# A graph network on one core: the loop of the layers turns once per group of edges in place of once per three

**Trace summary.** How to read it: one execution, slowest core, us unless ns; L and a number is a source line. 1 busy time by engine, 2 the same in 40 slices (tenths; PEclk the granted TensorE clock), 3 DMA queues, 4 the chain that set the end, 5 groups by cost and what they waited for, 6 DMA issues and landing times.

```text
span 5015.2 us, 141200 instructions
## 1 busy us (share of the span) xinstructions
PE 4290.3 (86%) x50439; PEld 4184.1 (83%) x50440; DVE 4013.0 (80%) x7711; ACT 2713.4 (54%) x6908; POOL 3263.2 (65%) x2584
## 2 busy tenths in 40 slices
PE   3456565589999999889999998999999889989898
PEld 2455555589999999879999996999999789889896
DVE  7788887267777777778888888898888788778787
ACT  3799999267777777743333435343333443333334
POOL 0088888237777777567777762777776367667672
PEclk7777777799999999989999999999999999999998
DMA  9955555757777777578888875888888678778784
GB/s 119 312 189 189 167 192 180 228 181 248 248 248 248 249 253 249 181 243 278 272 271 271 278 257 164 274 280 266 277 285 265 196 230 270 245 252 268 247 269 135
DMA packets 665270, 1188.18 MB, mean 237 GB/s; under 512 B 152090, under 2 KB 489836, under 8 KB 664828
## 3 DMA queue, kind: packets, MB, share of 16 engines
q1 hardware_dynamic: 440796, 833.33, 52.3%
q10 hardware_dynamic: 142848, 181.89, 12.0%
q0 software_dynamic: 81184, 166.43, 10.6%
HBM read 966.87 MB, written 214.44 MB: 236 GB/s over the span
## 4 chain that ended last, share of the span: by engine, by line
PE 79%; issue 9%; DVE 4%; SPq 2%; DMA 2%; POOL 1%; ACTq 1%; ACT 1%; DVEq 0%; POOLq 0%; PEld 0%; PEldq 0%
PE ps L1715 24%; PE ps L1701 17%; PE ps L1631 12%; PE ps L1618 10%; PE ps L1725 6%; PE ps L1580 3%; PE ps L1581 3%; PE ps L1570 3%; PE ps L1768 1%; POOL unit_x L715 1%; ACTq L812 1%; DVE unit_x L1383 0%; DVE bn L1513 0%; ACTq L813 0%; PE ps L1770 0%
## 5 line engine op out<-in xcount | busy, mean ns | idle before, releaser
L715 POOL DMA_INDIRECT unit_x<-gin_rows,unit_src x1449 | 1832.5, 1265 | 707.5 <-issue 452.8
L672 POOL DMA_INDIRECT attr_by_slot<-abuf,ridx x1080 | 1371.9, 1270 | 544.3 <-issue 327.5
L926 ACT ACTIVATE sums<-sums 128x512 f32<-128x512 f32 x1512 | 832.6, 574 | 1364.2 <-DVE sums L1406 1342.1
L1715 PE MATMUL ps<-dst_hot,sums 128*128 128x128 f32 x10584 | 1545.3, 287 | 11.5 <-ACT sums L926 7.2
L1715 PEld LDWEIGHTS ps<-dst_hot,sums 128*128 128x128 f32 x10584 | 1335.9, 196 | 14.1 <-ACT sums L926 11.4
L1701 PE MATMUL ps<-x_parts,src_turned 128*128 128x128 bf16 x15876 | 1169.7, 223 | 155.5 <-issue 119.0
L1701 PEld LDWEIGHTS ps<-x_parts,src_turned 128*128 128x128 bf16 x15876 | 1046.0, 101 | 182.9 <-issue 166.0
L1406 DVE TENSOR_TENSOR sums<-ps,sums 128x512 f32<-128x512 f32 x1512 | 907.9, 619 | 324.5 <-PE ps L1701 311.5
L1398 DVE TENSOR_TENSOR dst_hot<-iota_one,dl_slot 128x896 f32<-128x896 f32 x756 | 822.5, 1088 | 0.6 <-issue 0.3
L835 ACT ACTIVATE val<-ps,val 128x128 f32<-128x128 f32 x2597 | 721.4, 377 | 179.8 <-DVE val L1249 179.8
L1631 PE MATMUL ps<-val,src_hot 128*128 128x129 f32 x5194 | 696.5, 283 | 1.4 <-DVE sums L1189 0.9
(11 more groups left out here) (242 smaller groups left out, 4137.0 us busy)
## 6 DMA issues: line engine op xcount, KB each, us to landing
sums<-attr_by_slot SPq DMA_DIRECT2D x756, 448.0 KB
src_turned<-rows_by_group SPq DMA_DIRECT2D x756, 224.0 KB
turned_hot<-rows_by_block ACTq DMA_DIRECT2D x392, 384.0 KB
attr_by_slot<-zeros SPq DMA_DIRECT2D x36, 3136.0 KB, 26.3
unit_attr<-in_edge_attr SPq DMA_DIRECT2D x204, 448.0 KB
abuf<-in_edge_attr SPq DMA_DIRECT2D x72, 960.0 KB
unit_x<-gin_rows,unit_src POOLq DMA_INDIRECT x1449
attr_by_slot<-abuf,ridx POOLq DMA_INDIRECT x1080
```

The lines of the kernel that those rows point to most:

```text
L672: pool.indirect_dma_start(out=attr_table, out_offset=bass.IndirectOffsetOnAxis(ap=ridx[:, g, t0 + t:t0 + t + 1], axis=0), in_=abuf[:, k % ...
L715: pool.indirect_dma_start(out=unit_x[:, k % 2, t, :], out_offset=None, in_=gin_rows[n], in_offset=bass.IndirectOffsetOnAxis(ap=unit_src[:, ...
L926: act.activation(attr[:, first:first + tiles, :], attr[:, first:first + tiles, :], ACT.Relu).then_inc(s_msg, 1)
L1715: ins = pe.matmul(ps[:, 7, 0:WINDOW], attr[:, b, :], dst_hot[:, c % HOTS, b % G_TILES, :], start=(b == 0), stop=(b == BLOCKS - 1))
```

**Old kernel.**

- time, median of 3 runs (lowest to highest): 5005.54 us (5000.27 to 5013.61)
- profiled execution: its own time / its span: 5016.91 us / 5015.2 us
- PE busy, weight loads busy: 4290.3 us (86%), 4184.1 us (83%)
- VectorE, ScalarE, GpSimd busy: 4013.0 (80%), 2713.4 (54%), 3263.2 us (65%)
- chain that ended last: PE 79%, issue 9%, DVE 4%
- PE MATMUL L1701, L1715, L1725 busy: 1169.7, 1545.3, 347.2 us
- idle of PE just before L1701, ended by issue: 119.0 us of 155.5
- queue of instruction fetches (q8), whole span: 356 packets, 5.83 MB
- q8 from 4260 to 4900 us / from 1300 to 1800 us: 74 packets, 1.21 MB / none listed

**Reference program.**

```python
def _L1_gnn_ref(x, edge_index, edge_attr, batch, W1, b1, g_mlp, be_mlp, W2, b2, g_out, be_out):
    src, dst = (edge_index[0], edge_index[1])
    for i in range(3):
        msg = jax.nn.relu(x[src] + edge_attr)                     # 200000 x 128
        aggr = jax.ops.segment_sum(msg, dst, num_segments=6250)
        h = (x + aggr) @ W1[i] + b1[i]
        h = jax.nn.relu(_bn(h, g_mlp[i], be_mlp[i]))
        h = _bn(h @ W2[i] + b2[i], g_out[i], be_out[i])
        x = jax.nn.relu(h) if i != 2 else h
    return x

h = jnp.maximum(_layernorm(x), 0.0)
x = x + _L0_gnn_ref(h, W, a, edge_weight, edge_index)             # edge attention, softmax-like sums by src
h = jnp.maximum(_layernorm(x), 0.0)
x = x + _L1_gnn_ref(h, edge_index, edge_attr, batch0, W1, b1, g_mlp, be_mlp, W2, b2, g_out, be_out)
```

**Modification.** The loop's body becomes one group. The places that went round by a counter over three groups (PSUM bank of a half, slot of the one-hot targets, buffer of a unit) are now lists that repeat within a group, with the distance to the last use of the same place computed by `since`. The one-hot targets get four slots in place of three. A unit's work moves to other halves: VectorE prepares it at half 1 of seven (5 before), TensorE sums it at half 2 (6 before), VectorE adds its window to the sums at half 6 (half 3 of the next seven before). The first two groups and the last are written out, and the loop makes 33 turns per layer. The numbers of products, of vector operations and of bytes loaded per group are the same. The core of the diff (ScalarE and SyncE change in the same way):

```diff
-BY_ROUND = 3
-R_HALVES = BY_ROUND * G_HALVES
-ROUNDS = 12
-BUCKETS = BY_ROUND * ROUNDS
-BANKS = 6
+BUCKETS = 36
+
+BANK = (0, 1, 2, 3, 4, 0, 1, 5, 2, 3, 0, 1, 4, 5)
+HOT = (0, 1, 2, 3, 0, 1, 2)
+BANKS, HOTS = max(BANK) + 1, max(HOT) + 1
+
+
+def since(places):
+    n = len(places)
+    return [next(d for d in range(1, n + 1) if places[(k - d) % n] == places[k]) for k in range(n)]
+
+
+BANK_SINCE, HOT_SINCE = since(BANK), since(HOT)
 G_LEAD = 3
 FIRST = 4
-HOTS = 3
 TURN_LEAD = 3
-KEEP_AT = 3
+SUM_AT = 2
+KEEP_AT = 6
 WINDOW_AT = 2
-ADD_AT = 5
+ADD_AT = 1
+LOAD_AT = 4
 
 U = 7
 UE = P * U
 UNITS_AT = BUCKETS * GE
 BY_UNIT = G_CHUNKS
-R_UNITS = R_HALVES // BY_UNIT
-LATE = 2
+G_UNITS = G_HALVES // BY_UNIT
+LATE = 3
...
-                def round_of(i, more, first=False):
-                    last = isinstance(i, int) and i == ROUNDS - 1
-                    for h in range(R_HALVES):
+                def group_of(i, more, first=False):
+                    last = isinstance(i, int) and i == BUCKETS - 1
+                    for h in range(G_HALVES):
                         c = h // 2
                         if last and h == LAST_LEFT:
                             add_left()
@@ -1466,22 +1470,15 @@
                         if h % 2 == 1:
                             if first and c + PART_LEAD < G_CHUNKS:
                                 rest(c + PART_LEAD)
-                            if c + TURN_LEAD < R_HALVES // 2:
+                            if c + TURN_LEAD < G_HALVES // 2:
                                 turn_sources(i, c + TURN_LEAD)
                             elif more:
-                                turn_sources(i + 1, c + TURN_LEAD - R_HALVES // 2)
-                        r, k = h // G_HALVES, unit_at(i, h)
-                        if h % G_HALVES == WINDOW_AT:
-                            if r > 0:
-                                add_window(i, r - 1)
-                            elif not first:
-                                add_window(i - 1, BY_ROUND - 1)
-                        if h % BY_UNIT == KEEP_AT:
-                            if h < BY_UNIT:
-                                if not first:
-                                    add_unit_window(i - 1, R_UNITS - 1)
-                            elif unit_at(i, h - BY_UNIT) is not None:
-                                add_unit_window(i, unit_at(i, h - BY_UNIT))
+                                turn_sources(i + 1, c + TURN_LEAD - G_HALVES // 2)
+                        k = unit_at(i, h)
+                        if h == WINDOW_AT and not first:
+                            add_window(i - 1)
+                        if h % BY_UNIT == KEEP_AT and k is not None:
+                            add_unit_window(i, k)
                         if h % BY_UNIT == ADD_AT and k is not None:
                             add_unit(i, k)
 
@@ -1489,11 +1486,12 @@
                 for c in range(TURN_LEAD):
                     turn_sources(0, c)
                 rest(1)
-                round_of(0, True, first=True)
-                with vec.Fori(1, ROUNDS - 1) as i:
-                    round_of(i, True)
-                round_of(ROUNDS - 1, False)
-                add_window(ROUNDS - 1, BY_ROUND - 1)
+                group_of(0, True, first=True)
+                group_of(1, True)
+                with vec.Fori(2, BUCKETS - 1) as i:
+                    group_of(i, True)
+                group_of(BUCKETS - 1, False)
+                add_window(BUCKETS - 1)
...
+                    pe.wait_ge(s_pre, halves_before + G_HALVES * i + h + 1 - BANK_SINCE[h] + BANKS)
...
-                            ins = pe.matmul(ps[:, h % BANKS, k * D:(k + 1) * D], src_turned[:, b * P:(b + 1) * P], x_parts[:, part, b, :],
+                            ins = pe.matmul(ps[:, BANK[h], k * D:(k + 1) * D], src_turned[:, b * P:(b + 1) * P], x_parts[:, part, b, :],
...
-                def round_of(i, more):
-                    last = isinstance(i, int) and i == ROUNDS - 1
-                    for h in range(R_HALVES):
+                def group_of(i, more):
+                    last = isinstance(i, int) and i == BUCKETS - 1
+                    for h in range(G_HALVES):
                         if last and h == LAST_LEFT:
                             sum_left_messages()
-                        if h + G_LEAD < R_HALVES:
+                        if h + G_LEAD < G_HALVES:
                             gather(i, h + G_LEAD)
                         elif more:
-                            gather(i + 1, h + G_LEAD - R_HALVES)
+                            gather(i + 1, h + G_LEAD - G_HALVES)
                         sum_half(i, h)
-                        if h % BY_UNIT == BY_UNIT - 1 and unit_at(i, h) is not None:
+                        if h % BY_UNIT == SUM_AT and unit_at(i, h) is not None:
                             if last and unit_at(i, h) == 1:
                                 pe.wait_ge(s_left_added, n + 1)
                             sum_unit(i, unit_at(i, h))
 
                 for h in range(G_LEAD):
                     gather(0, h)
-                round_of(0, True)
-                with pe.Fori(1, ROUNDS - 1) as i:
-                    round_of(i, True)
-                round_of(ROUNDS - 1, False)
+                group_of(0, True)
+                group_of(1, True)
+                with pe.Fori(2, BUCKETS - 1) as i:
+                    group_of(i, True)
+                group_of(BUCKETS - 1, False)
```

More of the change, by code:

```diff
@@ L101 @@
 LOADS_THEN = 22
-LAST_LEFT = BY_UNIT + KEEP_AT + 1
+LAST_LEFT = KEEP_AT + 1
 STEPS = T // STEP
@@ L110 @@
 TRASH = BUCKETS * SLOTS
-assert 0 < TAIL < GE and TAIL_P == 64 and G_TILES * G_CHUNKS == BLOCKS and R_HALVES % BANKS == 0 and A_CHUNKS % A_SLOTS == 0
+assert 0 < TAIL < GE and TAIL_P == 64 and G_TILES * G_CHUNKS == BLOCKS and min(BANK_SINCE) > G_LEAD and A_CHUNKS % A_SLOTS == 0
 assert BLOCKS - 1 - LEFT_AT == BLOCKS - TAIL_BLOCKS - 1 and G_TILES == U
-assert (ROUNDS - 1) * R_UNITS < UNITS + LATE < ROUNDS * R_UNITS and LATE % 2 == 0 and REST_P == 64 and 1 < REST_U <= U and R_UNITS % 2 == 0
+assert UNITS + LATE == BUCKETS * G_UNITS and G_UNITS == 2 and REST_P == 64 and 1 < REST_U <= U
 def build(nc, x, src, dst, edge_attr, edge_weight, W, a, W1, b1, g_mlp, be_mlp, W2, b2, g_out, be_out, out):
@@ L398, in normed, with unit, unit_at, half_place @@
                 eng.wait_ge(s_normed[0], CHUNKS + c // 2 + 1)
-        def unit(i, k):
-            return R_UNITS * i + k - LATE
-        def unit_at(i, h):
+        def unit(g, k):
+            return G_UNITS * g + k - LATE
+        def unit_at(g, h):
             k = h // BY_UNIT
[L407 to L419, removed]
+            return k if not isinstance(g, int) or 0 <= unit(g, k) < UNITS else None
+        def half_place(k):
+            return (k + LATE) % 2
+        def tiles_of(g, k):
+            return REST_U if isinstance(g, int) and unit(g, k) == UNITS - 1 else U
+        def of_place(n, g, k, whole, rest):
+            p = half_place(k)
+            of_layer = whole * len(range(p, UNITS, 2)) + (rest - whole if (UNITS - 1) % 2 == p else 0)
+            last = rest if isinstance(g, int) and unit(g, k) == UNITS - 1 else whole
+            return n * of_layer + whole * (g + (k - LATE - p) // 2) + last
         def gathered(n, i, k):
-            return 16 * of_parity(n, i, k, U, REST_U)
+            return 16 * of_place(n, i, k, U, REST_U)
         def attr_loaded(n, i, k):
-            return 16 * of_parity(n, i, k, 1, 2)
+            return 16 * of_place(n, i, k, 1, 2)
         def rows_kept(g):
@@ L585, in load_unit @@
                     full = EDGES - REST_P
-                    sp.dma_start(unit_attr[:, k % 2, 0:REST_U - 1, :], edge_attr[REST_AT:full].rearrange("(k p) d -> p k d", p=P)).then_inc(s_ua[k % 2], 16)
-                    sp.dma_start(unit_attr[0:REST_P, k % 2, REST_U - 1, :], edge_attr[full:EDGES]).then_inc(s_ua[k % 2], 16)
+                    sp.dma_start(unit_attr[:, half_place(k), 0:REST_U - 1, :], edge_attr[REST_AT:full].rearrange("(k p) d -> p k d", p=P)).then_inc(s_ua[half_place(k)], 16)
+                    sp.dma_start(unit_attr[0:REST_P, half_place(k), REST_U - 1, :], edge_attr[full:EDGES]).then_inc(s_ua[half_place(k)], 16)
                 else:
@@ L590, in load_unit, with load_group @@
                     of = of[slice(u, u + 1) if isinstance(u, int) else bass.ds(u, 1)]
-                    sp.dma_start(unit_attr[:, k % 2, :, :].rearrange("p k d -> p (k d)"), of.rearrange("o p e -> (o p) e")).then_inc(s_ua[k % 2], 16)
-            def load_halves(n, i, begin, end):
-                for h in range(begin, end):
+                    sp.dma_start(unit_attr[:, half_place(k), :, :].rearrange("p k d -> p (k d)"), of.rearrange("o p e -> (o p) e")).then_inc(s_ua[half_place(k)], 16)
+            def load_group(n, i):
+                for h in range(G_HALVES):
                     if h % 2 == 0:
-                        load_chunk(n, BY_ROUND * i + h // G_HALVES, h % G_HALVES // 2)
```

(116 more changed lines are left out.)

**Effect.** New time over old: 1.0032, so close to no change.

The changed kernel takes 5028.27 us (median of 14 runs, 5020.88 to 5035.28) against 5014.24 us (14 runs) for the kernel before on the same chip: a ratio of 1.0032, 95% interval 1.0023 to 1.0042. It is slower by a third of a per cent. Its profiled execution has a span of 5042.7 us.

What follows compares the result with a forecast made beforehand. The prediction took TensorE to set the pace in the layers, with a stop at every turn of its loop. From 5005 us it took 192 for the stops and added 50 for the window: 4863, rounded to 4860 us, range 4810 to 4930.

Steps and rivals of the forecast that it cites:

- The stops at the turns: TensorE's stops at each turn of the layers' three-group loop vanish with a one-group body, saving 192 us over ten turns each.
- The wait for the window: At each group's window addition, lost cover and VectorE's earlier unit preparation cost about 0.5 us in 108 groups, some 50 us.
- The rival named: In the layers' loop, a turn costs as much whatever its body: 324 us added, 5330 us; slower side given 0.04.
- VectorE's load: In the layers, VectorE is busy 520 of 610 us, over 90% at the shorter period, so not all 192 us come.

**Why the prediction was wrong.**

**The main cause.** The change did two things that nearly cancel, by coincidence of their sizes. The loop of one group per turn saves 182 us (5003.5 to 4821.4 us, with the unit's work left at its old halves), and moving the unit's work to half 1 and half 2 of seven costs 198 us (4821.4 to about 5019.5 us, which is the changed kernel on the same scale: 5003.5 times its measured ratio of 1.0032). With the unit's work at its new halves TensorE waits up to 1.8 us at every change of group, 105 waits and 179.1 us in the profile, for VectorE to add the group's window to the sums before bank 7 can be used again. Between the two profiled executions (5042.7 and 4822.5 us) these waits make 174 of 220 us. Some 22 us more are the eight products behind each wait, which take 1.16 us in the chain in place of 0.95. Six groups that took 26.5 us in place of 24.9 make 10, and 14 us lie ahead of the layers, where the change touches no code.

**The stops at the turns: right in mechanism and size.** The prediction said that TensorE stood still at each turn of the three-group loop and that the stops would vanish with a shorter body, worth 192 us. They vanished: 119.0 us of idle time with no releaser went, and the instruction queue moved 80 packets in place of 356. Measured alone, the short loop gave 182 us. The closeness is in part luck. The prediction counted ten stops in each layer, but a loop of ten turns jumps back nine times, and the trace has nine turns with a stop in each layer, as from 3243.96 to 3831.47 us. Its own prices times nine would have given 173 us.

The 182 us are more than the 119 us of visible stops, because after most stops the granted clock of TensorE (the share of full speed that it is given) is low for a while. These are stretches of the kernel before, just behind a stop of 4.19 us, a little later, and behind a stop of 2.78 us (columns: stretch, us, PE, PEld, DVE, ACT, POOL, granted clock, DMA share, GB/s):

```profile
3248.10:3252.90 4.80, 4.75 (x34) 4.70 (x35) 2.72 (x5) 0.53 (x1) 0.93 (x1) 0.53 0.33 98
...
3252.90:3260.00 7.10, 7.10 (x89) 7.04 (x88) 6.41 (x11) 3.15 (x5) 3.18 (x2) 1.00 0.67 201
...
3616.10:3620.10 4.00, 4.00 (x50) 3.98 (x51) 3.33 (x7) 0.99 (x2) 2.03 (x2) 1.00 0.60 206
```

In the first, TensorE ran at about the lower of its two levels (1.2 GHz of 2.4), and the loading of weights for eight f32 products took 1.83 us (at 3248.97 us) against 0.97 us in the steady part. Around that stop two units lie 17.94 us apart (3242.45 and 3260.39 us) where 11.45 is the rule, so a stop of 4.19 us cost 6.5 us. Behind the stop of 2.78 us the clock stayed at 1.00, and it cost 3.0 us (units at 3611.74 and 3626.18 us). So a price taken from the length of a turn, stops and slow clock together, is the right one.

The Trainium skill, "Runtime: NRT & Kernel Launch", section "Instruction fetch mechanics", says that each engine's instruction memory is refilled in 16 KiB blocks of 256 instructions, and that a taken branch to a target outside the current window of two such blocks stalls for a fetch. The traces agree for the long body: q8 moved 1.21 MB in 74 packets, 16 KB each, over some eight turns. They do not bear out a window of two blocks, which would be 512 instructions: bodies of about 550 and 640 products and weight loads went round without a stop, and q8 moved next to nothing there. The measurement decides. That the fetch is what TensorE waits for at a stop is inferred from the two going together (both with the long body, neither with the short one); no view names it as the releaser.

**The wait for the window: the step that failed.** The mechanism was right and its size was wrong. The prediction saw both sides, that the unit's 1.51 us of products would no longer hide the addition and that VectorE would now prepare a unit just ahead of it, and then took off "about 0.5 us in each of 108 groups". The term measured 198 us, 1.8 us a group, nearly four times that. No row stood behind the 0.5. The profile before could have given most of it: the last sum of a group gave way to the unit's products at 3294.57 us, the window was added by 3296.05 us, and of these 1.5 us TensorE can fill only the gather of one half, 0.5 us. Taking away the cover of 1.5 us thus leaves about 1 us, and 1.7 us of unit work (0.62 and 1.09) put ahead of the addition makes it worse, less what slack VectorE has. The two runs with one of them undone show the parts. With the preparation alone moved behind the addition of the group's window, the cover still missing, the kernel took 4912.7 us and the wait was 0.7 us: 91 us above the kernel with both at the old halves. With the unit's sum (and the addition of its window) back at the old half and the preparation still early it took 4868.4 us: 47 us above, of which 27 are three waits at the starts of the layers. Together they cost 198 us, 60 more than the two added up. With the cover, VectorE's delay is nearly hidden; without it, it counts in full.

**The rival named: fallen.** "A turn costs as much whatever its body" would have given 5330 us. With 33 turns per layer and the old halves the kernel took 4821.4 us and no wait of issue was listed before the gather.

**VectorE's load: not the limit.** The prediction used its share of busy time as a reason for the loss. With the short loop and the old halves VectorE was busy 640.60 of 690 us inside the first layer, 93%, and TensorE kept its 22.92 us a group without a pause. What counted is not how busy VectorE is but what stands in its queue ahead of the one operation on which TensorE waits.

**The range.** 4810 to 4930 us holds the three other kernels with one group per turn (4821.4, 4868.4 and 4912.7 us, told above) but not the changed one: its upper end allowed for 1.1 us a group.

What stays open: in the profiles the layers begin 10 us later after the change than before (first gather at 2157.4 against 2147.5 us), in code that the change doesn't touch; with one group per turn and the old halves it was 2143.4 us. No run tests why.

**What to carry to other kernels.**

When a buffer is handed back between two engines once per period (here a PSUM bank: last sum, addition, first sum), find what each engine does between the two ends of the hand-over, and treat that work as part of the schedule: independent work on the waiting engine covers the hand-over, and work ahead of it in the other engine's queue lengthens it. If a loop is rewritten and side work moves to new places with it, price the move by itself from the timeline, in us per period times the number of periods. A stop that recurs once per turn and that nothing releases, while the instruction queue moves packets, was cured here by a shorter body, and its price is the difference of period, not the length of the stop.

**What the runs showed of the hardware.**

A loop of one group, about 550 products and weight loads, turned 33 times per layer without a stop before the gather, while one of three groups, about 1640, stopped TensorE by 2.0 to 4.2 us at each of the nine jumps back in a layer, once in the first two layers and twice (2.6 and 4.2 us, for example) in the third. The difference in time of the whole kernel is 182 us over 27 jumps, 6.7 us each. The stops themselves are 119.0 us of it.

What comes on top is, by the examples here, the granted clock. Behind a stop of 4.19 us it was 0.53 for 4.8 us, and behind one of 2.78 us it stayed at 1.00. A wait of 1.7 to 1.8 us in each group usually left it at 1.00, but not always: in the changed kernel it was 0.52 behind a wait of 1.76 us,

```profile
2519.20:2522.40 3.20, 3.20 (x21) 3.14 (x22) 1.76 (x4) 0.87 (x2) 2.39 (x3) 0.52 0.79 287
```

and that group took 26.52 us where its neighbours took 24.9. So a short wait that recurs can cost more than its length now and then.
